# Inputs laid out transposed by the host, and a new order of the preparation, in a two-layer attention kernel

### What does this kernel compute?

```
x = x + L0(x, cond)        # per-token linear map 256 -> 256, built from cond, q_right and a gate (quaternion products)
x = x + attention(rms(x) * g1 + b1)     # 16 heads of 16 channels, no mask, softmax over 1024 keys, then Wo
x = x + swiglu(rms(x) * g2 + b2)        # hidden width 1024: silu(x gate^T) * (x hid^T) @ out^T
g1, b1, g2, b2 = cond @ w^T + bias      # per sequence, 256 values each
```

### What was edited?

The host now passes x, Wq to Wo and the feed-forward weights already transposed, and the small parameters in one array (`coef`, 128 x 39). Gone from the kernel are the transposes `x_T`, `W`, `bias` and `par`, their copies, and 16 one-column copies in the opening of VectorE. x1 is now copied out of PSUM by VectorE instead of ScalarE, after the squares; `w_hi` is cast by ScalarE from SBUF and `w_lo` subtracted by GpSimd (it was VectorE). The list `prep` has a new order: the tiles j = 0 and 1 of chunks 0 and 1 come early, tiles 2 and 3 of chunk 1 and chunks 2 and 3 come in the tail, among the maxima. VectorE makes the low part only for those four early tiles (`direct`), which get two more buffers; GpSimd makes the other 12. SP walks the same list: it issues stack 0, the copies of ones and stack 1 after the fourth early tile, then saves tile by tile, and stack 2 after tile (1, 3). The 12 pieces of feed-forward weights are read transposed and split by GpSimd alone in steps 7 to 48, one load of 512 KB in every eighth step.

```diff
-        fw_steps = [half_done + d for d in (31, 32, 37, 38, 45, 46, 50, 51, 55, 56, 60, 61)]
-        placed |= {step: ("FW", n) for n, step in enumerate(fw_steps)}
-        fw_loads = {half_done + 24: 0} | {fw_steps[2 * r - 1] + 1: r for r in range(1, 6)}
+        fw_loads = {8 * r + 4: r for r in range(6)}
+        fw_steps = {8 * r + 7 + i: 2 * r + i for r in range(6) for i in range(2)}
...
-        tiles_first = 2
-        maxima_first = 4
-
-        prep = [("x_T", 0), ("bias",), ("W",), ("L0", 0), ("SC", 0), ("x_T", 1), ("L0", 1), ("SC", 1), ("xs_T", 0)]
-        prep += [("x_T", 2), ("L0", 2), ("xs_T", 1)] + qkv(0) + [("SC", 2)] + qkv(1)
-        prep += [("switch",), ("xs_T", 2), ("x_T", 3), ("L0", 3)]
-        tail, pending = qkv(2)[:4] + [("xs_T", 3)] + qkv(2)[4:] + qkv(3), list(first_items)
-        prep += tail[:tiles_first] + [("item", it) for it in pending[:maxima_first]] + [("SC", 3)]
-        tail = tail[tiles_first:]
+        maxima_first = 2
+        early = [("W", 0), ("L0", 0), ("SC", 0), ("L0", 1), ("xs_T", 0), ("SC", 1), ("W", 1), ("L0", 2),
+                 ("QK", 0, 0), ("QK", 0, 1), ("xs_T", 1), ("SC", 2)]
+        early += [("V", 0, 0), ("QK", 1, 0), ("QK", 1, 1), ("V", 0, 1)]
+        early += [("L0", 3), ("SC", 3), ("QK", 0, 2), ("QK", 0, 3), ("xs_T", 2), ("V", 1, 0), ("V", 1, 1)]
+        tail = [("QK", 1, 2), ("QK", 1, 3)] + qkv(2) + [("xs_T", 3)] + qkv(3)
+        pending = list(first_items)
+        prep = early + [("switch",)] + [("item", it) for it in pending[:maxima_first]]
...
-            save_parts(0)
-            save_parts(1, (0, 1))
-            load_stack(0)
-            save_parts(1, (2, 3))
-            save_parts(BCH)
-            load_stack(1)
-            load_max(0)
-            save_parts(BCH + 1)
-            load_stack(2)
+            for step in prep:
+                what, rest = step[0], step[1:]
+                if what == "L0" and rest[0] + 2 < NCH:
+                    wait_filled(sp, "L0", rest[0], 1)
+                    load_x(rest[0] + 2)
+                elif what == "QK":
+                    save_parts(*rest)
+                    if rest == (1, 1):
+                        load_stack(0)
+                        copy_ones()
+                        load_stack(1)
+                    elif rest == (1, 3):
+                        load_stack(2)
+                elif step == ("item", ("T", 0)):
+                    load_max(0)
...
+            def low_weights(i):
+                pool.wait_ge(w_hi_ready, i + 1)
+                hi, lo = (w_hi[:, i, :, :], w_lo[:, i, :, :]) if i < 3 else (wo_hi[:, :, :], wo_lo[:, :, :])
+                nc.gpsimd.tensor_tensor(lo, w_raw[:, i, :, :], hi.bitcast(f32), ALU.subtract).then_inc(w_lo_ready, 1)
...
-            split_maxima(0)
+            wait_preparation(pool)
             for step in range(NSTEP):
+                if step in fw_steps:
+                    n = fw_steps[step]
+                    pool.wait_ge(f_loaded, 16 * (n // 2 + 1))
+                    nc.gpsimd.tensor_copy(fw_dst(n, 0), f_raw[:, n % 2, :]).then_inc(fw_hi_ready, 1)
+                    pool.wait_ge(fw_hi_ready, n + 1)
+                    nc.gpsimd.tensor_tensor(fw_dst(n, 1), f_raw[:, n % 2, :], fw_dst(n, 0).bitcast(f32), ALU.subtract
+                                            ).then_inc(fw_ready, 1)
...
             def part1(c, j):
+                n = rest_no.get((c, j))
                 wait_filled(act, "QK", c, j)
-                if c:
-                    act.wait_ge(parts_saved[j], 16 * c)
+                if c >= (2 if j < DIRECT else 1):
+                    wait_saved(act, j, c - (2 if j < DIRECT else 1))
...
-            dve.wait_ge(norms_rooted, 1)
-
-            link(nc.vector.tensor_scalar(small[:, 12:16], qc[:, 0:4], small[:, 10:11], qc[:, 6:7], ALU.mult, ALU.mult))
-            nc.vector.tensor_scalar(small[:, 16:20], small[:, 12:16], -1.0, None, ALU.mult)
-            link(nc.vector.tensor_scalar(small[:, 20:22], qc[:, 4:6], small[:, 11:12], None, ALU.mult))
...
-            for j, row in enumerate(signed):
-                part = slice(QUAT * (j % 2), QUAT * (j % 2) + QUAT)
-                for k, i in enumerate(row):
-                    last = nc.vector.tensor_copy(right[part, j // 2, k:k + 1], small[part, 12 + i:13 + i])
-            link(last)
+            link(nc.vector.scalar_tensor_tensor(out=small[:, 24:32], in0=qc[:, 15:23], scalar=qc[:, 6:7],
+                                                in1=qc[:, 23:31], op0=ALU.mult, op1=ALU.mult))
...
+                if what == "L0":
+                    c = rest[0]
+                    for pair in range(2):
+                        t = c * CT + 2 * pair
+                        dve.wait_ge(squares_done, t + 2)
+                        nc.vector.tensor_copy(x1[:, t:t + 2, :], bank_of("L0", c, pair).rearrange("p (t d) -> p t d", t=2)
+                                              ).then_inc(free_sem("L0", c, pair), 1)
```

More of the change, by code:

```diff
@@ L55, with build @@
 DVE_CHUNKS = 3
-DVE_PARTS = 2
+DVE_NORMS = 2
+DIRECT = 2
+COEFS = 39
 QEPS, NEPS = 1e-8, 1e-6
-def build(nc, x, cond, q_right, gate, wq, wk, wv, wo, g1w, g1b, b1w, b1b, g2w, g2b, b2w, b2b,
-          gate_w, hid_w, out_w, out):
+def build(nc, xt, cond, coef, wt, gwt, ft, out):
     f32, f32r, bf16 = mybir.dt.float32, mybir.dt.float32r, mybir.dt.bfloat16
@@ L203, in max_items @@
             first = HU + LEAD + 2 * step
[L204 to L207, removed]
+            return [("max", first), ("max", first + 1)] if first < UNITS else []
         def side_items(step):
@@ L246, in build, with direct, part_buffer @@
             pending = pending[take:]
+        def direct(c, j):
+            return c < BCH and j < DIRECT
+        qk_tiles = [step[1:] for step in prep if step[0] == "QK"]
+        qk_no = {tile: i for i, tile in enumerate(qk_tiles)}
+        rest_no = {tile: i for i, tile in enumerate(tile for tile in qk_tiles if not direct(*tile))}
+        def part_buffer(c, j):
+            return 4 + j if j < DIRECT and c % 2 else j
         ring, width = [0], [8]
-        plan_tile(("par",), 7)
         def plan_ring(key):
@@ L259, in build @@
                 width[0], ring[0] = 4, 0
[L260 to L265, removed]
+            elif step[0] in ("L0", "xs_T"):
                 for i in range(2):
@@ L319, in build @@
         parts_ready = sem("parts_ready")
-        parts_saved = [sem(f"parts_saved{j}") for j in range(4)]
+        parts_saved = [sem(f"parts_saved{i}") for i in range(4 + DIRECT)]
         stack_loaded = [sem(f"stack_loaded{i}") for i in range(SLOTS)]
@@ L408, in fw_dst @@
             if r < 4:
-                w, half = r // 2, r % 2
-                return (fw_hi, fw_lo)[part][:, w, i, half * 512:half * 512 + 512]
+                return (fw_hi, fw_lo)[part][:, r // 2, r % 2, i * 512:i * 512 + 512]
             ht = 4 * (r - 4) + 2 * i
@@ L474, in load_stack @@
                 for j in (hg // 2 * 2, hg // 2 * 2 + 1):
[L475 removed]
+                    for c in range(BCH):
+                        wait_saved(sp, j, b * BCH + c)
                 ch, tok = slice(hg * GH * DH, (hg + 1) * GH * DH), slice(b * SEQ, (b + 1) * SEQ)
@@ L586, in split_maxima @@
                                         ALU.subtract).then_inc(nmax_split, 1)
+            for step in prep:
+                if step[0] == "SC":
+                    inverse_root(0, step[1])
+                elif step[0] == "W":
+                    for i in range(2):
+                        low_weights(2 * step[1] + i)
+                elif step[0] == "xs_T" and step[1] >= DVE_NORMS:
+                    low_part(step[1])
+                elif step == ("item", ("T", 0)):
+                    split_maxima(0)
+                elif step[0] == "QK" and not direct(*step[1:]):
+                    c, j = step[1:]
+                    n = rest_no[c, j]
+                    wait_evacuated(pool, "QK", c, j)
+                    parts = qk_parts[part_buffer(c, j)]
+                    nc.gpsimd.tensor_tensor(parts[:, 1, :], qk_rest[n % 3][:, :], parts[:, 0, :].bitcast(f32),
+                                            ALU.subtract).then_inc(parts_ready, 1)
             def normalise(n):
@@ L995, in _ @@
                         scale_tokens(0, c, x1, xs[c % 2], xs_ready)
-                elif what == "xs_T":
+                elif what == "xs_T" and rest[0] < DVE_NORMS:
                     c = rest[0]
-                    if 2 <= c < DVE_CHUNKS:
-                        wait_filled(dve, "V", c - 2, 1)
-                    for kt in range(KT if c < DVE_CHUNKS else 0):
+                    for kt in range(KT):
                         wait_evacuated(dve, "xs_T", c, kt)
@@ L1253, in _ @@
                         pe.wait_ge(rot_ready, 1)
-                    for kt in range(KT):
-                        wait_evacuated(pe, "x_T", c, kt)
+                    pe.wait_ge(x_loaded[c], 16)
                     for pair in range(2):
@@ L1313, in _ @@
```

(2 more changed lines are left out.)

301 lines of the change are left out of this document (119 added, 182 removed).

### What does the profiler show before the change?

How to read it: one execution, slowest core, us unless ns; L and a number is a source line. 1 busy time by engine, 2 the same in 40 slices (tenths; PEclk the granted TensorE clock), 3 DMA queues, 4 the chain that set the end, 5 groups by cost and what they waited for, 6 DMA issues and landing times.

```text
span 617.4 us, 11073 instructions
## 1 busy us (share of the span) xinstructions
PE 579.6 (94%) x4466; PEld 327.8 (53%) x4466; DVE 389.1 (63%) x438; ACT 390.8 (63%) x776; POOL 148.4 (24%) x165
## 2 busy tenths in 40 slices
PE   4797789599999999999999999999999999999998
PEld 4686355233333333334444333333346988888887
DVE  5442567489999999987877989999112452121211
ACT  3556223388888888888888887787786442222221
POOL 2101123000000000012452532212332464323322
PEclk9899769699999999999999999999999999999999
DMA  6149480900520701602401610111110001000011
GB/s 193 40 152 158 167 136 12 222 11 5 76 30 4 104 2 29 80 4 45 61 2 23 84 39 2 37 37 36 37 35 1 1 2 35 1 29 6 1 35 34
DMA packets 19284, 31.01 MB, mean 50 GB/s; under 512 B 3587, under 2 KB 11403, under 8 KB 19235
## 3 DMA queue, kind: packets, MB, share of 16 engines
q1 hardware_dynamic: 14962, 25.61, 21.2%
q10 hardware_dynamic: 4272, 4.72, 2.5%
HBM read 19.47 MB, written 10.75 MB: 49 GB/s over the span
## 4 chain that ended last, share of the span: by engine, by line
PE 82%; DVE 5%; DMA 4%; ACT 4%; issue 2%; SPq 1%; ACTq 0%; POOL 0%; DVEq 0%
PE psum L1108 27%; PE psum L1129 23%; PE psum L1227 21%; PE psum L1082 5%; DVE nmax L964 5%; PE psum L1211 4%; PE psum L1261 2%; ACT prob L809 2%; DMA k_st<-scr_qk 2%; DMA scr_qk<-qk_parts 1%; ACT ot L816 1%; DMA w_raw<-in_L_cond_Wo 1%; SPq L482 1%; PE psum L1170 1%; ACT squares L676 0%
## 5 line engine op out<-in xcount | busy, mean ns | idle before, releaser
L964 DVE TENSOR_REDUCE nmax<-psum 128x1 f32<-128x1024 f32 x256 | 310.6, 1222 | 62.0 <-PE psum L1129 61.8
L809 ACT ACTIVATE prob<-psum 128x512 f32<-128x512 f32 x512 | 277.6, 597 | 58.1 <-PE psum L1211 30.2
L1129 PE MATMUL psum<-k_st,q_st 48*128 48x512 f32 x512 | 188.8, 464 | 9.6 <-DVE nmax L964 5.7
L1211 PE MATMUL psum<-q_st,k_st 50*128 50x512 f32 x512 | 190.6, 451 | 6.5 <-ACT prob L809 6.0
L1227 PE MATMUL psum<-prob,v_sb 128*17 128x256 f32 x2048 | 162.2, 389 | 4.6 <-ACT ot L816 4.2
L1129 PEld LDWEIGHTS psum<-k_st,q_st 48*128 48x128 f32 x512 | 77.5, 193 | 116.6 <-DVE nmax L964 65.6
L1211 PEld LDWEIGHTS psum<-q_st,k_st 50*128 50x128 f32 x512 | 78.1, 187 | 20.8 <-ACT prob L809 18.6
L1066 DVE TENSOR_TENSOR h_f<-psum,silu_g 128x512 f32<-128x512 f32 x32 | 22.1, 691 | 95.1 <-PE psum L1108 88.6
L1227 PEld LDWEIGHTS psum<-prob,v_sb 128*17 128x17 f32 x2048 | 34.7, 96 | 86.8 <-ACT prob L809 62.9
L865 ACT ACTIVATE silu_g<-psum 128x512 f32<-128x512 f32 x32 | 19.1, 596 | 78.7 <-PE psum L1108 78.6
L654 POOL TENSOR_TENSOR h_lo<-h_f,h_hi 128x512 fp32r<-128x512 f32 x32 | 41.5, 1296 | 71.1 <-ACT h_hi L841 71.1
(11 more groups left out here) (130 smaller groups left out, 584.2 us busy)
## 6 DMA issues: line engine op xcount, KB each, us to landing
scr_qk<-qk_parts SPq DMA_DIRECT2D x16, 512.0 KB, 4.0
q_st<-scr_qk SPq DMA_DIRECT2D x48, 128.0 KB, 4.7
k_st<-scr_qk SPq DMA_DIRECT2D x48, 128.0 KB, 7.7
x_in<-in_x SPq DMA_DIRECT2D x3, 512.0 KB, 3.9
out_x<-attn SPq DMA_DIRECT2D x3, 512.0 KB, 2.9
f_raw<-in_L_cond_gate_w ACTq DMA_DIRECT2D x2, 512.0 KB, 3.8
f_raw<-in_L_cond_hid_w ACTq DMA_DIRECT2D x2, 512.0 KB, 4.8
f_raw<-in_L_cond_out_w ACTq DMA_DIRECT2D x2, 512.0 KB, 3.7
```

The source lines that it names most:

```text
L809: nc.scalar.activation(prob[(GH * s + h) % PR][:, :], e_bank("S", s, h), ACT.Exp).then_inc(e_used, 1)
L964: nc.vector.tensor_reduce(out=nmax[:, b, e, pair, t:t + 1], in_=slot, axis=AX.XY, op=ALU.max, negate=True).then_inc(max_used, 1)
L1129: return nc.tensor.matmul(max_slot(item)[:, half, :], q_st[g % SLOTS][rows, pair, lt * P:(lt + 1) * P], k_st[g % SLOTS][rows, pair, half * ...
L1211: nc.tensor.matmul(e_bank("S", s, i), k_st[g % SLOTS][rows, pair, kt * P:(kt + 1) * P], q_st[g % SLOTS][rows, pair, half * HALF:(half + 1) ...
```

### How fast was the old version?

| | |
|---|---|
| median of 3 runs | 619.46 us (619.2 to 622.55) |
| profiled execution | 619.63 us, of which the span from first to last instruction is 617.4 us |
| TensorE busy | 579.6 us (94%) |
| VectorE, ScalarE, GpSimd busy | 389.1, 390.8, 148.4 us (63%, 63%, 24%) |
| mean granted TensorE clock | 0.97 of full |
| chain that ended last | TensorE 82%, VectorE 5%, DMA 4%, ScalarE 4% |

### What did the forecast say?

Preparation was taken to be bound by a chain of latencies through memory, attention by TensorE. From 619.63 us, less 17.8 for preparation and 7.5 for weights, plus 1 for shared access, came 595.3, forecast 595 us, range 586 to 607.

### Faster or slower?

Run time went down by 3.9%.

The changed kernel took 598.24 us (median of 4 runs, 593.68 to 600.27) against 621.0 beside it: ratio 0.961 [0.952, 0.970]. The forecast was 595 us in a range of 586 to 607. The profiled execution is the fastest of the four, 593.68 us, of which the span is 591.9; before it was 617.4.

A forecast was written before the change was run, and what follows sets the result against it.

The forecast's parts named there:

- Opening: Start of preparation, parameters to first L0: L0 starts at 8.7 us and ends at 14.1, before it was 17.5.
- Stack 0: Preparation from first L0 to the stack's issue: issued at 36.4 us against 48.97, first maximum at 51.1, 12.6 us earlier.
- the shared access of GpSimd and VectorE: Preparation: GpSimd's `w_lo` meets VectorE's scaling of chunk 1 at their SBUF interface, costing 1 us, bounds 0 and 3.
- Tail: First maximum to first exponential: SP's queue has the last word, first exponential at 97 instead of 114.8, 17.8 us gained.
- TensorE's work in the tail: Ten QK tiles, four V tiles and 28 maxima after the first maximum: 34 us at the full clock.
- Weights: Twelve transposed feed-forward pieces leave late attention: 8.1 us gained, taken as 7.5 after 0.6 for collisions and friction.
- Delayed read-back: Attention: weight loads at steps 20 and 36 fall beside stacks and delay the maxima's read-back; 0.6 us with other friction.
- Stacks that mix: Preparation: stack 1 and the ones share transfers with stack 0, which lands 11 us later; 604 us, chance 0.12.
- A low clock through the tail: TensorE stays at 1.2 GHz through the tail, the new order brings 1.5 us; 611 us, chance 0.07.
- A low clock in attention: The low clock holds on into attention, 0.85 us lost per half step; slower, over 617 us, chance 0.03.

The follow-up runs named there:

- the last experiment: Changed kernel with second buffers, chunk 3's transposes ahead, second low weight parts early, and stack 2 issued behind chunk 3's saves: 588.74 us, ratio 0.949.
- the second profile: The changed kernel run again without any edit, as yardstick: 598.19 us, ratio 0.963; its profiled execution took 603.49 us.
- the moved line: Kernel before the change, with SP issuing the read-back of the first maxima behind chunk 3's saves: 610.34 us, ratio 0.982.
- the first with repeats: Changed kernel with chunk 3's transposes ahead, plus three repeats of a maxima product in the first attention step: 594.02 us, ratio 0.957.
- a pause: Changed kernel with four small transfers, each waited for, between TensorE's preparation and attention: 607.26 us, ratio 0.974.

### Why was the prediction right, and where it was off?

- **Opening.** Forecast: first L0 at 8.7, its end 14.1, first QK tile 22.9. Measured 7.67, about 14.3, 22.56. The steps hold, but two sizes missed and cancelled: VectorE began at 3.42 and not at 4.45, and the first L0 took 6.61 us and not 5.4. The working blamed a lowered clock for its 5.4; the profile gives 1.00 for these 6.61 us, so what made them long stays open.
- **Stack 0.** Forecast 36.4, measured 38.47; most of the 2.1 are the shared access of GpSimd and VectorE, charged in the sum with 1 us (0 to 3). It lengthened the scalings by 1.96, and with the two engines apart stack 0 is issued 1.78 earlier and the first exponential comes 1.48 earlier. The Trainium skill (GPSIMD Engine Reference, Specifications) says that the two share an SBUF interface; the trace agrees, 3.10 us beside GpSimd's products against 1.14 without. First maximum 52.18 for 51.1, or 52.1 with that 1 us: the transfers took 13.7 us and not 14.7, which hid the rest.
- **Tail.** ScalarE's wait ended at 66.2 (forecast 64) and the first maxima were back at 91.3 (90), so up to chunk 3 the queue's times were right to 2.2 us. The last saves, forecast to have landed by 96.5, were issued until 98.5 and landed at about 101 (each took 2.7 to 3.4 us), because their tiles came late. **The step that failed is the last one**: "So the first exponential is at 97", set by those saves. It came at 101.79, set by TensorE, which waited 3.70 us for chunk 3's low parts, then worked at 1.2 GHz until 88.6 and had five QK and V tiles with their maxima left. The working asked what TensorE has to do (34 us) and what the queue has to do, but never followed chunk 3 from its transposes, in the middle of the tail, to its first product. The gain was 13.0 us and not 17.8. The queue was only the next bound: once TensorE's waits are gone it decides (96.08), and putting it in order gives 93.03.
- **TensorE's work in the tail.** The 34 us were too small as well: TensorE was busy 44.50 of the tail's 49.61 us at a clock of 0.87, an estimate of 38 us at the full clock (44.50 less 13% of 49.61), and 39 by the row of the last experiment. The chain shows 0.66 us for a maximum's two products (95.66 to 96.32) where the working had 0.5, which is 4.5 us over 28. So the tail's 49.6 us are 38 of work, 6 of lowered clock and 5 of waits; the forecast had 45.9 by the queue alone, with TensorE's 34 inside them.
- **Weights.** Forecast 7.5 (8.1 less 0.6 for collisions), measured 8.2. The early stretches kept 20.7 us with GpSimd busy 4.5 us a stretch, so nothing was to be taken off. SP's waits for the write of the maxima make 36.2 us in total, of which 5.6 are the first, in preparation; the other fifteen make 30.6, before 29.1 (30.2 less the first one's 1.1).
- **Delayed read-back.** The Trainium skill (DMA: Bandwidth & Descriptors, Issuing engines are not separate DMA queues) says that transfers of all issuers share 16 engines. For the weights the price was nothing. In the tail one small write took 5.9 and 8.6 us behind stack loads and 1.44 ahead of them; SP issued both there, so that says nothing on different issuers.
- **Rivals.** Stacks that mix: not so. A low clock through the tail: 0.87 on the mean, with 0.50 only for some us at a time, which still cost the 6 us above. A low clock in attention: its price was rightly read (0.85 us lost in 2.14; in the 20.5 us at 1.2 GHz of the second profile 8.7 were lost, 30.23 against 21.49), but it comes in some runs and not in others, before and after. The chances have a slip: 0.75, 0.12, 0.07 and 0.03 are all faster, which is 0.97 where 0.94 is given.

By terms, 13.0 + 8.2 make 21.2 us, the forecast had 24.3, the medians say 22.8: the tail was 3.8 us short after the 1 us for the shared access, the weights 0.7 over. That the profiled execution, 593.68, lies near the 595.3 of the sum is luck: the 4.25 us of the first eight steps made up for the tail. And the 13.0 hang on one profile of the old preparation, which varies by 4.5 us (the moved line, above). How much of it is due to the transposes that the host now makes and how much to the new order was not run apart.

### What carries over to other kernels?

When a stage is bound by a chain through memory, write down for each engine not only its work but the last operand of its last piece, here a chunk's own normalisation and split. In a queue that works in order, a small transfer that waits for a result stands behind large loads and ahead of ready saves; ask of each position what it holds back, since one moved step was worth about 5 us of preparation in the old kernel and 3 in the new one without its other waits. Compare two profiles from the point where the kernels begin to differ: what is earlier ahead of it is not the edit's. And take a gain from one profile only after the medians show it: 4.25 us here were the clock of that one execution.

### What did the runs show that was not expected?

In the first attention steps the clock was at 1.2 GHz for some time in every profile but two (the changed kernel's first and the first with repeats): for 3 to 7 us in six of them and for 11 to 27 in the others. Eight steps of the same work took from 21.48 to 30.48 us in executions of under 600 us (33.10 in one of 603.16). It fell after 9 us of idle time as after a wait of 0.3; a pause did not lengthen it in the one profile that has one, and with the short wait open it held once and fell in other profiles. What sets the length stays open, and with it some 9 us between the runs of one kernel.
